# Two early output stores of a graph layer merged into one store behind the last load

## The edit

The first two groups are no longer stored when each is normalized. ScalarE waits, ahead of the last group's square root, until both are normalized and the last load of the last group has landed; then it stores the seven blocks (columns 0 to 447 of `out`, 1,792 bytes in each of 128 partitions) with one DMA. The last group's own store stays as it was, and the wait at the end is for two stores.

```diff
@@ sync_program
             sp.wait_ge(normed_ready, LAST + 1)
             sp.dma_start(out[:, group_cols(LAST)], normed[:, group_cols(LAST)]).then_inc(out_stored, 16)
 
-            sp.wait_ge(out_stored, 16 * len(GROUPS))
+            sp.wait_ge(out_stored, 16 * 2)
@@ scalar_program
             act.wait_ge(eps_ready, 1)
             for g, (blocks, _) in enumerate(GROUPS):
+                if g == LAST:
+
+                    act.wait_ge(normed_ready, LAST)
+                    act.wait_ge(adj_loaded[LAST][-1], 16)
+                    early = slice(0, FIRST_BLOCK[LAST] * D)
+                    act.dma_start(out[:, early], normed[:, early]).then_inc(out_stored, 16)
 
                 act.wait_ge(var_ready, g + 1)
                 nc.scalar.activation(std[:, 0:blocks], mean_var[:, 0:blocks, 1], ACT.Sqrt,
                                      bias=eps[:]).then_inc(std_ready, 1)
-                if g < LAST:
-
-                    act.wait_ge(normed_ready, g + 1)
-                    act.dma_start(out[:, group_cols(g)], normed[:, group_cols(g)]).then_inc(out_stored, 16)
```

## What the kernel has to compute

```python
def _L0_gnn_ref(x, adj, u):                  # x, u: (8192, 64); adj: (8192, 8192), float32
    keep = (u >= 0.1).astype(x.dtype)
    x_drop = x * keep / (1.0 - 0.1)
    return jnp.matmul(adj, x_drop)
x = _layernorm(x + _L0_gnn_ref(x, adj, L0_gnn_u), axis=-1)   # eps 1e-5, no scale or shift
```

## The kernel as it stood

| | before |
|---|---|
| time, median of 3 | 125.99 us (125.33 to 126.14) |
| span of the profiled execution, slowest core | 124.1 us |
| spans of the 8 cores | 122.0 to 124.1 us |
| PE busy | 77.3 us (62%) |
| DVE, ACT busy | 16.1 us (13%), 2.2 us (2%) |
| DMA | 38.06 MB, mean 307 GB/s |
| loads' queue (q1), share of 16 engines | 92.2% |
| stores' queue of ScalarE (q10) | 288 packets, 0.23 MB, 0.5% |
| chain that ended last | DMA 53%, SyncE's queue 32%, PE 11% |

### One profiled run, no edit

One profiled execution on the slowest core, in us unless ns is written; L12 is line 12 of the kernel. 1 busy time (PEld: TensorE's weight loads), 2 busy tenths in 40 slices (PEclk: granted clock), 3 DMA queues, 4 the chain that ended last, 5 costly groups with the idle time before them and its releaser, 6 DMA issues.

```text
span 124.1 us, 938 instructions; the slowest of 8 cores (122.0 to 124.1 us)
## 1 busy us (share of the span) xinstructions
PE 77.3 (62%) x402; PEld 29.6 (24%) x402; DVE 16.1 (13%) x48; ACT 2.2 (2%) x4; POOL 1.1 (1%) x8
## 2 busy tenths in 40 slices
PE   0009935479443676965709887556398674749990
PEld 0002211021110111211101143222042222149990
DVE  0300110302103011030030104300000000100602
ACT  0000000000000000000000003100000000000000
POOL 3000000000000000000000000000000000000000
PEclk9999999958999855599996799999959999986999
DMA  3999999999998999999999999999999999999710
GB/s 70 244 296 283 356 341 300 358 326 371 338 323 316 327 388 322 323 345 356 327 341 327 339 348 345 315 334 348 302 315 345 323 336 349 330 353 306 251 43 11
DMA packets 6627, 38.06 MB, mean 307 GB/s; under 512 B 864, under 2 KB 1504, under 8 KB 3168
## 3 DMA queue, kind: packets, MB, share of 16 engines
q1 hardware_dynamic: 6336, 37.78, 92.2%
q10 hardware_dynamic: 288, 0.23, 0.5%
HBM read 37.75 MB, written 0.26 MB: 306 GB/s over the span
## 4 chain that ended last, share of the span: by engine, by line
DMA 53%; SPq 32%; PE 11%; issue 1%; DVE 1%; ACT 0%
DMA adj_ring<-adj_chunks 53%; SPq L140 24%; PE acc L173 9%; SPq L134 8%; PE back L201 1%; PE back L180 1%; DVE normed L258 0%; ACT std L162 0%; DVE stats L244 0%; PE back L211 0%; DVE mean_var L249 0%; DVE rstd L253 0%
## 5 line engine op out<-in xcount | busy, mean ns | idle before, releaser
L173 PE MATMUL acc<-adj_ring,x_and_u 128*64 128x512 f32 (+2 forms) x376 | 74.0, 541 | 43.9 <-DMA adj_ring<-adj_chunks 43.7
L173 PEld LDWEIGHTS acc<-adj_ring,x_and_u 128*64 128x64 f32 x376 | 26.4, 157 | 90.5 <-DMA adj_ring<-adj_chunks 59.8
L221 DVE SCALAR_TENSOR_TENSOR x_and_u<-x_and_u 128x512 f32<-128x512 f32 x8 | 5.5, 693 | 53.9 <-DMA x_and_u<-xu 53.9
L232 DVE COPY acc_sb<-acc 128x512 f32<-128x512 f32 (+2 forms) x3 | 1.5, 514 | 38.6 <-PE acc L173 38.6
L226 DVE TENSOR_SCALAR x_and_u<-x_and_u 128x512 f32<-128x512 f32 x8 | 3.4, 426 | 0.3
L162 ACT ACT_TABLE_LOAD x1 | 1.3, 1283 | 76.5 <-DVE mean_var L249 76.5
L180 PE MATMUL back<-twofold,acc_sb 128*128 128x64 f32 x16 | 2.4, 281 | 0.0
L180 PEld LDWEIGHTS back<-twofold,acc_sb 128*128 128x128 f32 x16 | 2.0, 191 | 0.8 <-issue 0.8
L237 DVE TENSOR_TENSOR summed<-back,x_and_u 128x256 f32<-128x256 f32 (+1 forms) x2 | 0.8, 392 | 10.0 <-PE back L180 10.0
L258 DVE TENSOR_SCALAR normed<-summed,mean_var,rstd 128x64 f32<-128x64 f32 x7 | 1.7, 311 | 0.1
L162 ACT ACTIVATE std<-mean_var,eps 128x4 f32<-128x4 f32 (+2 forms) x3 | 0.9, 296 | 43.3 <-DVE mean_var L249 43.3
(11 more groups left out here) (6 smaller groups left out, 0.7 us busy)
## 6 DMA issues: line engine op xcount, KB each, us to landing
adj_ring<-adj_chunks SPq DMA_DIRECT2D x16, 1024.0 KB, 28.4
adj_ring<-adj_chunks SPq DMA_DIRECT2D x10, 1152.0 KB, 34.8
x_and_u<-xu SPq DMA_DIRECT2D x8, 512.0 KB, 25.9
adj_ring<-adj_chunks SPq DMA_DIRECT2D x1, 1280.0 KB, 36.6
adj_ring<-adj_chunks SPq DMA_DIRECT2D x1, 960.0 KB, 36.0
adj_ring<-adj_chunks SPq DMA_DIRECT2D x1, 768.0 KB, 35.6
adj_ring<-adj_chunks SPq DMA_DIRECT2D x1, 640.0 KB, 36.3
adj_ring<-adj_chunks SPq DMA_DIRECT2D x1, 448.0 KB, 33.7
```

The costliest lines, as they stand in the source:

```text
L173: return nc.tensor.matmul(acc[g][half * D:(half + 1) * D, 0:cols], drop_tile(t), adj_ring[:, at:at + cols], start=first, stop=last)
L221: nc.vector.scalar_tensor_tensor(out=x_and_u[:, u_cols], in0=x_and_u[:, u_cols], scalar=P_DROP, in1=x_and_u[:, x_cols], op0=ALU.is_ge, op1 ...
L232: nc.vector.tensor_copy(acc_sb[:, 0:blocks * P], acc[g][:, 0:blocks * P]).then_inc(acc_copied, 1)
```

## A guess before measuring

The prediction took the stream of loads to bound the kernel. Removing two stores from the loads' time was counted as 0.4 us in all, the added store as off the path: 125.99 less 0.4, 125.6 us, range 124.8 to 126.3 us.

## On the chip

New time over old: 0.9939, so faster.

| | before | after |
|---|---|---|
| time, median of 22 runs each | 126.24 us (125.33 to 129.25) | 125.45 us (124.14 to 126.79) |
| ratio to before | | 0.9939, 95% interval 0.9917 to 0.9961 |
| span of the profiled execution, slowest core | 124.1 us (core 7) | 124.5 us (core 3) |
| spans of the 8 cores, mean | 123.1 us | 123.1 us |

A forecast was written before the change was run, and what follows sets the result against it.

The forecast's parts named there:

- The loads bound the kernel: Chain waits on one load from 73.66 to 110.24 us; bytes taken from the stream before that come back nearly in full.
- The first store: First group's 128 KB store, wholly among the loads: moving it away gives back about 0.43 us at 307 GB/s.
- The sum: Total gain at the kernel's end from moving both early stores out of the loads: 0.4 us.
- The second store: Second group's 96 KB store, issued at 117.79 us after the loads: costs nothing there, at most some 0.3 us on other cores.
- The large store: Added 224 KB store, issued about 118.3 us, takes about 2.7 us, landing at 121.0 before the last store's issue at 122.58.
- The way to slower: 224 KB store takes 9.1 us beside neighbours' loads, kernel about 129.3 us; given little, slower by over 1% 0.05.

## Review

### Why the prediction was right, and where its sizes were off

The prediction said 125.6 us, within 1% of before, and 125.45 us was measured. The main cause of the outcome is the one it named: the first group's store of 128 KB no longer shares the DMA engines with the loads. With that store alone moved behind the last load, and the second group's left as it was, the kernel ran at 0.9946 of the time before (0.9914 to 0.9977), as the whole change did at 0.9939 (0.9917 to 0.9961). What it had too small is the price of that store: it counted the bytes alone, and the loads lost about twice as many.

- **The loads bound the kernel, and what leaves their stream comes back at the end.** Right. The DMA engines are full from 20 to 110 us (busy 96% or more in every 10 us of every core, at 317 to 355 GB/s, before and after), and one wait of about 36.6 us for a load lies in the chain that ended last in both. Without the store the last group's first matmul began 0.56 us earlier on the mean of the cores. The Trainium skill, "HBM Reference", section "Specifications (TRN2)", gives about 358 GB/s for each core when both cores of a pair stream; the trace agrees, with 331 GB/s before and 336 after on the mean of the cores between 79 and 107 us.
- **The first store is worth its bytes at the mean rate, 0.43 us.** Right in kind, too small. Its own packets are worth that: in the trace of before they take 3.8% of 16 engines for 10 us, which is 0.38 us, and five more stores like it cost 2.05 us, 0.41 us each (0.28 to 0.55). But the loads lost more than that to the first one. Between 79 and 107 us they moved 9.06 to 9.23 MB on the 16 cores of the two traces with this store at 79 us, and 9.24 to 9.50 MB on the 32 cores of the four traces without it; the means are 9.16 and 9.40 MB. Those 0.24 MB are the store's 0.13 MB and as much again, by an estimate 0.7 us at the 336 GB/s of the stream. The second part lies just behind the store: it landed at about 88 us, and from 87 to 91 us the engines moved 283 to 319 GB/s on those 16 cores and 318 to 359 GB/s on the 32. Why the stream is slower there was not tried. Three added stores ahead of 107 us took only about their own bytes from the loads (0.35 MB for 0.39 MB), so the price of an added store did not show it. The Trainium skill, "DMA: Bandwidth & Descriptors", section "Issuing engines are not separate DMA queues", says that transfers issued by different engines interleave on the same 16 DMA engines; the trace agrees: with 0.52 MB stored between 79 and 107 us from ScalarE's queue, the total stayed at 332 GB/s and the share of SyncE's loads fell to 94.2%.
- **The sum, 0.4 us.** Right in direction, small in size: the measured gain is 0.77 us (0.49 to 1.05), and the forecast lies just below the interval. The three other kernels without that early store gained 0.68 us (0.29 to 1.08; only this store late), 0.58 us (0.21 to 0.94; one store of both groups, not waiting for the last load) and 0.43 us (-0.06 to 0.94; the first two groups not stored at all). The mis-sized term is the first store's; the 0.7 us estimated from its traces lies within all four intervals. That the time came within 0.15 us of the 125.6 forecast is partly luck, since the median before was 126.24 us in these runs and 125.99 us in the three that the forecast started from.
- **The second store costs nothing on the core in view, and at most some 0.3 us elsewhere, if TensorE has no backlog.** The outcome holds, though the core in view, the slowest before, was not typical: it issued this store at 117.8 us, while the seven others did at 115.3 to 116.9 us, among the last loads. With this store alone moved behind them, the kernel did not gain (1.003, 1.0001 to 1.006). The reason given is right as well: on all eight cores before, the last load that the chain of waits runs through had landed 2.3 to 7.6 us ahead of this store's issue, or on one core together with it (116.5 us), so the loads it met delayed nothing.
- **The large store lands at 121.0 us, ahead of the last one.** Right in kind. It was issued at 118.40 us (forecast 118.3) and took 2.0 us, where 2.7 us had been drawn through the two smaller stores (1.9 us for 96 KB, 1.5 us for 32 KB). That line was mis-sized: the 96 KB store still met the end of the loads. With it moved behind them it took 1.6 to 1.8 us on the eight cores. The landing left 0.5 to 2.5 us to the last store's issue, 2.5 us on the slowest core, so the error cost nothing; at 2.7 us the large store would have reached the last one's issue on some cores. Without any store of the seven blocks the kernel ran at 0.9966 (0.9926 to 1.0005), no faster than with the late one.
- **The way to slower: the large store takes 9 us, as the first one did, because neighbouring cores still load.** It did not come. Among its core's own loads the first store took 8.7 to 9.5 us on the eight cores; behind them 224 KB took 2.0 to 2.1 us, also on core 7, which issued it at 117.3 us, when the last loads of other cores were still to land (up to 119.4 us).

The wait for the last load adds nothing that was measured. With the merged store issued as soon as its rows were ready, the kernel ran at 0.9954 (0.9925 to 0.9983).

### What to carry to other kernels

Where a stream of loads keeps the DMA engines full, a store inside it can cost its bytes at the stream's rate and more, though it is in no chain of waits itself: here 0.4 us for 128 KB by its bytes, and about 0.7 us by what the loads lost. That holds for a store ahead of the load that the chain still waits for; the second group's store came behind that load and cost nothing. Move the first kind to where the engines run empty while compute finishes, and look at all cores, since the moment at which a store meets the loads differs between them. A gain of half a per cent is below the scatter of one profiled execution. Making the suspected cost several times larger, as five extra stores did here, gives the price of an added store; what the one in place costs is read better from the bytes that the loads moved in the same stretch, core by core, with it and without it.

### What the runs showed of the hardware

- A store of 128 KB amid a full stream of loads was followed by a slower stretch. It was issued at about 79 us and landed at about 88 us; from 87 to 91 us the engines moved 303 GB/s on the mean of 16 cores (283 to 319), and 335 GB/s on 32 cores of kernels without that store (318 to 359), with the engines busy 95% or more in both. Why is not known.
- Reads in rows of 1,024 bytes, spread over rows of 4,096 bytes in memory, cost more of the stream than stores in rows of 1,024 bytes: 3.55 us for 640 KB read (2.7 to 4.4), 2.05 us for 640 KB written (1.4 to 2.7), two intervals that just touch. A packet held its DMA engine for about 63 ns in the reads and 42 ns in the stores. Whether that is the direction, the addresses or the place in the loads (the last pair of reads was issued at 108 to 111 us, the last pair of stores at 105 to 106 us) was not tried.
- TensorE's granted clock moves more time in one execution than the change does. Stretches of core 7 before (us; busy time and instructions of each engine; granted clock, DMA share, GB/s):

```profile
110.00:112.00 2.00, 1.72 (x20) 1.72 (x22) 0.00 (x0) 0.00 (x0) 0.00 (x0) 0.65 1.05 343
112.00:114.00 2.00, 2.00 (x22) 2.00 (x21) 0.00 (x0) 0.00 (x0) 0.00 (x0) 0.50 0.94 313
114.00:115.00 1.00, 1.00 (x13) 0.83 (x9) 0.00 (x0) 0.00 (x0) 0.00 (x0) 0.99 1.01 288
```

TensorE had waited 2.40 us for a load, and began its next matmuls at 110.28 us; the clock was 0.65, then 0.50 (1.2 GHz), and 0.99 (2.4 GHz) in the stretch from 114 us on. Those 40 matmuls took 4.07 us, where core 0 of the same execution had 2.40 us: 1.67 us at the place where the last group's work begins. The wait before it does not decide this alone: core 0 had waited 2.60 us at the same place and kept 1.00.
